# Alignment and feed-forward kernel: early units one block sooner, the last block in halves, shorter seams

## The edit

It has four parts.

1. Early units 9, 10 and 11 stand behind blocks 3, 2 and 1 as before 8, 9 and 10 shifted: unit 8 now follows unit 7 within block 4, behind the borders of its stage. Nothing is expanded behind block 0 any more, and unit 11 is taken by ScalarE and the accumulating DMA like the others, not by VectorE.
2. Block 0's marks are copied and summed in two halves of 32 steps; dummy matmuls (`busy`) stand before the second half and before the last borders.
3. Forward to backward: the last block's choices are mapped in two parts, all but the last 8 steps ahead of the end; the padding of the block before it is done by GpSimd and not VectorE.
4. The first group's first mask is built in two halves of 256 columns; the low part of half of its first mix is made by VectorE; the last tile's value product, its gating and its store go in halves of 256 columns.

```diff
-UNIT_AT = {STAGE_BLOCK[u // B] - 1 - u % B: u for u in range(EARLY)}
+LATER = EARLY - B
+UNIT_AT = {STAGE_BLOCK[u // B] - 1 - u % B: u for u in range(LATER)}
+UNIT_AT.update({STAGE_BLOCK[u // B] - u % B: u for u in range(LATER + 1, EARLY)})
+ENDING = 9
+VALUES = ((7, 0, C),), ((7, 0, C // 2), (5, C // 2, C))
...
+            pool.wait_ge(choice_mapped, NBLK - 1)
+            for b in range(B):
+                q = choice[SEG * b:SEG * b + SEG, 0:TB, 0:W]
+                pool.affine_select(out=q, in_=q, compare_op=ALU.is_ge, fill=UP, base=SKEW * (SEG - 1) - 1,
+                                   pattern=[[-1, TB], [0, W]], channel_multiplier=-SKEW).then_inc(padded, 1)
...
+                lo = 0
+                if k == NBLK - 1:
+                    lo = LEN[k] - TIP
+                    act.wait_ge(fwd_tip, 1)
...
+                if k == 0:
+
+                    act.wait_ge(bwd_half, 1)
+                    act.activation(hist[:, 0, HALF:TB], ring_bytes[:, HALF:TB, 1:W + 1], ACT.Copy).then_inc(hist_half, 1)
+                act.wait_ge(bwd_block, i + 1)
+                m = n if k else HALF
+                act.activation(hist[:, k % 2, 0:m], ring_bytes[:, at:at + m, 1:W + 1], ACT.Copy).then_inc(hist_ready, 1)
...
+                    if B * stage == LATER:
+                        act.wait_ge(early_in_psum, JT * LATER)
+                        for m in range(JT):
+                            take_early(LATER, m)
+                            if m < 3 * UC:
+                                path_part(LATER + 1, m // 3, m % 3)
...
+                for lo, hi in ((0, n),) if k else ((HALF, TB), (0, HALF)):
+                    if lo:
+                        pe.wait_ge(hist_half, 1)
+                    else:
+                        if k == 0:
+                            pe.wait_ge(bwd_ending, 1)
+                            busy(10, 5)
+                        pe.wait_ge(hist_ready, i + 1)
...
+                    if B * STAGE_BLOCK.index(k) == LATER:
+                        early_expand(LATER)
+            busy(16, 5)
             row_counts(len(STAGES) - 1)
-            busy(5, 5)
+            busy(8, 5)
...
-            for a in range(2):
-                k = NBLK - 2 + a
-                rows = choice[:, TB * a:TB * a + LEN[k], 0:W]
-                dve.wait_ge(choice_mapped, k + 1)
+            for lo, hi in ((0, LEN[-1] - TIP), (LEN[-1] - TIP, LEN[-1])):
+                rows = choice[:, at + lo:at + hi, 0:W]
...
-            u = EARLY - 1
-            for m in range(JT):
-                n = JT * UNITS[u][1] + m
-                dve.wait_ge(early_added[m // 4], 16 * (EARLY - B))
-                dve.wait_ge(early_in_psum, JT * u + m + 1)
-                dve.tensor_tensor(acc[:, n], acc[:, n], ps[EBANK[m % 4]][:, :], ALU.add).then_inc(early_taken, 1)
...
-            build(0, 0, 2 * FW)
+            build(0, 0, FW)
             mid(0)
             mid_norm(0)
             border(0)
+            build(0, FW, 2 * FW)
             token_shift(0, 0)
+
+            dve.wait_ge(mix_high, 2)
+            dve.tensor_tensor(xk[1][:, 2:4], mix[:, 2:4], xk[0][:, 2:4].bitcast(FP32), ALU.subtract).then_inc(mix_split, 1)
```

More of the change, by code:

```diff
@@ L28 @@
 RING = 2 * TB
+HALF = TB // 2
+TIP = 8
 RAW = 4
@@ L244, in dtw_ffn_kernel @@
         choice_mapped = sem("choice_mapped")
+        fwd_tip = sem("fwd_tip")
+        tip_below = sem("tip_below")
+        padded = sem("padded")
         choice_written = [sem("choice_written0"), sem("choice_written1")]
@@ L255, in dtw_ffn_kernel @@
         bwd_block = sem("bwd_block")
+        bwd_half = sem("bwd_half")
+        bwd_ending = sem("bwd_ending")
+        hist_half = sem("hist_half")
         hist_ready = sem("hist_ready")
@@ L440, in _ @@
                         sp.dma_start(cun[SEG * b:SEG * b + SEG], skewed(stage, b)).then_inc(cun_loaded, 16)
-            for g in range(FG):
+            for g in range(FG - 1):
                 sp.wait_ge(y_ready, FT * (g + 1))
                 sp.dma_start(out_h[g], acc[:, FT * g:FT * g + FT]).then_inc(y_written, 16)
-            sp.wait_ge(y_written, 16 * FG)
+            for q, lo, hi in ((0, 0, C), (1, 0, C // 2), (1, C // 2, C)):
+                n = NTILE - FT + q
+                sp.wait_ge(y_ready, n + 1 + (lo > 0))
+                sp.dma_start(out_h[FG - 1, :, q, lo:hi], acc[:, n, lo:hi]).then_inc(y_written, 16)
+            sp.wait_ge(y_written, 16 * (FG + 2))
         @block.gpsimd
@@ L539, in _ @@
             load_parts(1)
-            for u in range(EARLY - 1):
+            for u in range(EARLY):
                 if u >= 1:
                     load_parts(u + 1)
+                if u % B == B - 1 and u < LATER:
+                    pool.wait_ge(cun_loaded, 16 * B * (u // B + 2))
                 tile = JT * UNITS[u][1]
@@ L551, in _, with low_mix @@
                                    accum_op=ALU.add).then_inc(early_added[h], 16)
-            load_parts(EARLY)
             load_parts(EARLY + 1)
-            def low_mix(g, m, dst):
-                for h in range(2):
+            def low_mix(g, m, dst, halves=range(2)):
+                for h in halves:
                     n = 4 * g + 2 * m + h
@@ L560, in low_mix @@
                                        dst[0][:, 2 * h:2 * h + 2].bitcast(FP32), ALU.subtract).then_inc(mix_split, 1)
-            low_mix(0, 0, xk)
+            low_mix(0, 0, xk, range(1))
             low_mix(0, 1, xr)
@@ L648, in map_choices @@
             def map_choices(k):
+                lo = 0
+                if k == NBLK - 1:
+                    lo = LEN[k] - TIP
+                    act.wait_ge(fwd_tip, 1)
+                    act.wait_ge(choice_written[k % 2], 16 * (k // 2))
+                    act.activation(choice[:, TB * (k % 2):TB * (k % 2) + lo, 0:W],
+                                   raw[:, TB * (k % RAW):TB * (k % RAW) + lo, :], ACT.Relu, bias=magic[:, 2:3],
+                                   scale=SPREAD).then_inc(tip_below, 1)
                 act.wait_ge(fwd_block, k + 2)
@@ L652, in map_choices @@
                     act.wait_ge(choice_written[k % 2], 16 * (k // 2))
-                act.activation(choice[:, TB * (k % 2):TB * (k % 2) + LEN[k], 0:W],
-                               raw[:, TB * (k % RAW):TB * (k % RAW) + LEN[k], :], ACT.Relu, bias=magic[:, 2:3],
+                act.activation(choice[:, TB * (k % 2) + lo:TB * (k % 2) + LEN[k], 0:W],
+                               raw[:, TB * (k % RAW) + lo:TB * (k % RAW) + LEN[k], :], ACT.Relu, bias=magic[:, 2:3],
                                scale=SPREAD).then_inc(choice_mapped, 1)
@@ L752, in _ @@
                 i, at, n = NBLK - 1 - k, TB * (k % 2), LEN[k]
-                act.wait_ge(bwd_block, i + 1)
                 if i >= 2:
                     act.wait_ge(cnt_in_psum, i - 1)
-                act.activation(hist[:, k % 2, 0:n], ring_bytes[:, at:at + n, 1:W + 1], ACT.Copy).then_inc(hist_ready, 1)
+                if k == 0:
[4 more added lines that the diff above has]
+                act.activation(hist[:, k % 2, 0:m], ring_bytes[:, at:at + m, 1:W + 1], ACT.Copy).then_inc(hist_ready, 1)
                 u = UNIT_AT.get(k)
@@ L775, in _ @@
                     .then_inc(cnt_rounded, 1)
-                if u is not None and u < EARLY - 1:
+                if u is not None:
                     for m in range(JT):
@@ L1002, in _ @@
                 i, at, n = NBLK - 1 - k, TB * (k % 2), LEN[k]
-                pe.wait_ge(hist_ready, i + 1)
                 if i >= 2:
                     pe.wait_ge(cnt_rounded, i - 1)
[L1006 to L1010, removed]
+                for lo, hi in ((0, n),) if k else ((HALF, TB), (0, HALF)):
[6 more added lines that the diff above has]
+                        pe.wait_ge(hist_ready, i + 1)
+                    sums = ps[k % 2][:, 2 * lo:2 * hi].rearrange("p (t q) -> p t q", q=2)
+                    pe.matmul(sums, identb[:, :], beside[:, lo:hi], start=True, stop=False)
+                    for j in range(W):
+                        cells = hist[:, k % 2, lo:hi, j].unsqueeze(2).broadcast_to([P, hi - lo, 2])
+                        last = pe.matmul(sums, identb[:, :], cells, start=False, stop=(j == W - 1))
                 last.then_inc(cnt_in_psum, 1)
@@ L1027, in expand @@
                     for i in range(UC):
-                        pe.wait_ge(late_pm_ready, UC * (b + (n >= 2 * FT)) + i + 1)
+                        pe.wait_ge(late_pm_ready, UC * (b + (n >= FT) + (n >= 2 * FT)) + i + 1)
                         for h in range(2):
@@ L1089, in _ @@
                         pe.wait_ge(rv_ready, n)
-                    product(ps[7][:, :], kact, lambda c: (every, c, slice(t, t + P)),
-                            wT, lambda c: (every, 2, c)).then_inc(v_in_psum, 1)
+                    for bank, lo, hi in VALUES[n == NTILE - 1]:
+                        product(ps[bank][:, lo:hi], kact, lambda c: (every, c, slice(t, t + P)),
```

(36 more changed lines are left out.)

## The computation

```python
# for each of 4 batches: small = ctx, large = layernorm(x)
D = sqrt(max(|a|^2 + |b|^2 - 2 a @ b.T, 0))            # 1024 x 1024
R[i, j] = D[i, j] + min(R[i-1, j], R[i, j-1], R[i-1, j-1])
# backtrack from (1023, 1023) by argmin of (diagonal, up, left)
expanded = zeros.at[j_idx].add(small[i_idx])
x = x + expanded
h = layernorm(x); h_prev = h shifted by one token
xr = mu_r*h + (1-mu_r)*h_prev;  xk = mu_k*h + (1-mu_k)*h_prev
x = x + sigmoid(xr @ W_r) * (square(relu(xk @ W_k)) @ W_v)
```

## The kernel as it stood

| what | before |
| --- | --- |
| device time, median of 3 runs (lowest to highest) | 1397.62 us (1396.16 to 1397.84) |
| profiled execution: its time, its span | 1395.85 us, 1394.0 us |
| VectorE busy, TensorE busy | 91%, 65% of the span |
| last forward step ends, first backward step starts | 675.17 us, 678.97 us |
| last backward step starts (its shuffle ends 1045.12 us) | 1044.76 us |
| VectorE's path copy, first and last end of the first mask build | 1060.27, 1061.09, 1063.17 us |
| first feed-forward matmul, start of steady groups | 1075.64, 1090.44 us |
| a steady group in the chain of waits | 19.4 us |
| counts to DRAM (64 KB) and back (64 KB), issue to landing | 2.4 us, 2.0 us |
| accumulating DMA of half a unit, issue to landing | 7.5 and 11.4 us |
| last matmul ends, last output DMA issued | 1389.3, 1390.86 us |
| granted TensorE clock 1045.12 to 1060.60, 1060.60 to 1090.40 | 0.74, 0.94 |

### Profiler output for the unedited kernel

One profiled execution on the slowest core, in us unless ns is written; L12 is line 12 of the kernel. 1 busy time (PEld: TensorE's weight loads), 2 busy tenths in 40 slices (PEclk: granted clock), 3 DMA queues, 4 the chain that ended last, 5 costly groups with the idle time before them and its releaser, 6 DMA issues.

```text
span 1394.0 us, 20471 instructions
## 1 busy us (share of the span) xinstructions
PE 899.8 (65%) x4225; PEld 642.9 (46%) x4225; DVE 1270.1 (91%) x9593; ACT 593.7 (43%) x891; POOL 188.3 (14%) x222
## 2 busy tenths in 40 slices
PE   6979999736633333333012246456558899999998
PEld 5834343313211111323012235445446788888886
DVE  7989999999999999999999999999995887786673
ACT  4645554324223332111001167565761555565553
POOL 6200000000000000000000000110111344344332
PEclk9989999977866775555555567677678999999999
DMA  9459654545468887447201128968593010010000
GB/s 325 59 98 167 120 134 86 118 74 124 69 145 224 228 226 194 74 75 262 77 18 36 33 54 194 219 149 194 143 204 87 16 61 31 16 61 31 31 31 31
DMA packets 198814, 157.53 MB, mean 113 GB/s; under 512 B 149120, under 2 KB 154240, under 8 KB 195872
## 3 DMA queue, kind: packets, MB, share of 16 engines
q1 hardware_dynamic: 171568, 73.48, 25.4%
q0 software_dynamic: 7760, 40.39, 12.5%
q10 hardware_dynamic: 19360, 42.34, 9.2%
HBM read 80.84 MB, written 52.28 MB: 95 GB/s over the span
## 4 chain that ended last, share of the span: by engine, by line
DVE 69%; PE 23%; SPq 3%; POOL 2%; issue 1%; DMA 1%; ACT 1%; POOLq 0%; DVEq 0%; ACTq 0%
DVE rrow L1168 18%; PE ps L1049 18%; DVE reg_b L1205 15%; DVE reg_b L1209 11%; DVE rrow L1164 10%; DVE reg_b L1172 5%; DVE reg_b L1176 4%; DVE mrow L1161 4%; SPq L356 3%; PE ps L1031 2%; PE ps L1041 1%; PE ps L995 1%; PE ps L901 1%; DMA d_scratch<-reg_b 1%; DMA reg_b<-d_scratch 0%
## 5 line engine op out<-in xcount | busy, mean ns | idle before, releaser
L1205 DVE TENSOR_TENSOR_SCAN reg_b<-reg_b 128x33 fp8e4<-128x33 bf16 x1120 | 324.5, 290 | 1.9
L1168 DVE TENSOR_TENSOR_SCAN rrow<-mrow,rrow,reg_b 128x33 f32<-128x33 f32 x1120 | 319.8, 285 | 0.0
L913 PE MATMUL ps<-reg_a,reg_b 128*128 128x512 f32 x448 | 212.4, 618 | 15.7 <-ACT reg_b L640 14.9
L1161 DVE TENSOR_TENSOR mrow<-rrow 128x32 f32<-128x32 f32 x1120 | 215.6, 193 | 6.0 <-DMA reg_b<-d_scratch 4.9
L1209 DVE STREAM_SHUFFLE reg_b<-reg_b 128x1 bf16<-128x1 bf16 x1120 | 169.3, 151 | 0.0
L1164 DVE STREAM_SHUFFLE rrow<-rrow 128x1 f32<-128x1 f32 x1120 | 169.0, 151 | 0.0
L1007 PE MATMUL ps<-reg_b,identb 128*128 128x128 f16 (+1 forms) x18 | 5.0, 280 | 230.5 <-ACT reg_b L756 230.5
L913 PEld LDWEIGHTS ps<-reg_a,reg_b 128*128 128x128 f32 x448 | 83.3, 196 | 111.0 <-issue 95.1
L653 ACT ACTIVATE reg_b<-reg_b,magic 128x2048 bf16<-128x2048 f16 (+1 forms) x18 | 35.2, 1957 | 211.6 <-DVEq L1160 197.1
L1172 DVE TENSOR_TENSOR reg_b<-rrow 128x64 fp8e5<-128x64 f32 x560 | 113.0, 202 | 0.0
L1176 DVE TENSOR_TENSOR reg_b<-mrow,rrow 128x64 fp8e5<-128x64 f32 x560 | 112.9, 202 | 0.0
(11 more groups left out here) (159 smaller groups left out, 2176.3 us busy)
## 6 DMA issues: line engine op xcount, KB each, us to landing
reg_b<-in_ctx SPq DMA_DIRECT2D x16, 1024.0 KB, 9.2
d_scratch<-reg_b ACTq DMA_DIRECT2D x64, 256.0 KB, 4.7
part_scratch<-halves ACTq DMA_DIRECT2D x32, 512.0 KB, 5.8
slot<-part_scratch POOLq DMA_DIRECT2D x16, 1024.0 KB, 14.3
reg_b<-d_scratch SPq DMA_DIRECT2D x56, 256.0 KB, 7.4
reg_a<-etmp POOLq DMA_DIRECT2D x11, 1024.0 KB, 7.5
reg_a<-reg_b POOLq DMA_DIRECT2D x11, 1024.0 KB, 11.4
choice_scratch<-reg_b ACTq DMA_DIRECT2D x16, 528.0 KB, 5.6
```

The costliest lines, as they stand in the source:

```text
L913: pe.matmul(ps[q % 4][:, :], ctxT[n % 2][:, k, P * b:P * b + P], xnT[:, k, N * b + C * h:N * b + C * h + C], start=(k == 0), stop=False)
L1161: dve.tensor_tensor(mrow[:, r, 0:W], rrow[:, (r - 1) % RR, 1:W + 1], rrow[:, (r - 1) % RR, 0:W], ALU.min).then_inc(dve_step, 1)
L1168: dve.tensor_tensor_scan(rrow[:, r, 1:W + 2], mrow[:, r, :], dring[:, k % 2, t % TB, :], rrow[:, r, 0:1], ALU.min, ALU.add).then_inc(dve_s ...
L1205: dve.tensor_tensor_scan(ring_out[:, t % RING, 1:W + 2], choice[:, t % RING, :], ring[:, (t + 1) % RING, 1:W + 2], ring[:, (t + 1) % RING, ...
```

## Measured

Change in run time: +0.62%.

| what | before | after |
| --- | --- | --- |
| device time, median of 6 runs (lowest to highest) | 1396.89 us (1395.20 to 1399.19) | 1405.55 us (1403.34 to 1408.38) |
| ratio, 95% interval | 1 | 1.0062 (1.0049 to 1.0075) |
| profiled execution: its time, its span | 1395.85 us, 1394.0 us | 1407.99 us, 1406.2 us |

A forecast was written before the change was run, and what follows sets the result against it. Where the change acts, one serial chain of VectorE's steps, and at their seams whatever VectorE waits for, was taken to bound the kernel. Gains of 2.1 + 4.5 + 2.2 + 1.2 = 10.0 us gave 1387.6 us, range 1384.5 to 1391.5.

The forecast's parts named there:

- Forward to backward: Seam between last forward and first backward step: padding and mapping leave VectorE about 1.3 us of work, 2.1 us gained.
- The seam's own term: Forward to backward: 3.43 us of VectorE padding, its second block behind a 1.15 us map, shrinks to about 1.3 us.
- the strongest way to the other side: Forward steps: GpSimd's four padding passes block VectorE for all of some 12 us, about 1399.6 us; slower given 0.04.
- Units moved and the last block halved: Behind the last backward step: expansion that alone hid 2.5 us goes, copy and counts are halved; together 4.5 us gained.
- the DMA's price: Counts' return behind the backward pass: two issues of 0.85 us and a landing of 2.0, landed about 1056.9.
- the allowance of 0.8 us for lateness: Block 0: ScalarE and TensorE late by several us from block 4's second unit, plus ten dummy matmuls; 0.8 us allowed.
- First group: Chain up to 1090.44: half a mask build less and half of GpSimd's work to VectorE, 1.1 us each, 2.2 us gained.
- Half a mask build: First group: half a mask build less on the chain, 1.1 us gained, where build(0) took 2.6.
- VectorE's share of the mix: First group: half of GpSimd's 2.49 us goes to VectorE, 1.1 us gained.
- Tail: Last issue to span's end 3.1 to about 2.5 us, half of two 0.69 us operations less 0.15: 1.2 us gained.

## Afterwards

### Why the prediction was wrong

**The main cause is the four GpSimd passes of the new padding: they cost 8.6 us of the forward walk, four times what they were to gain.** Forecast was 1387.6 us, measured 1405.55 us. With only the padding and mapping at the forward to backward seam changed, the kernel took 1404.05 us beside 1396.47 us, a loss of 7.6 us; with everything but that changed it took 1397.88 us, a loss of 1.4 us that is not clear of noise. The two add up to 9.0 us, and the whole change lost 8.7 us.

**Forward to backward: forecast 2.1 us gained.** The seam's own term was right: from the last forward to the first backward scan 2.07 us, 4.21 us before. The step that failed is that moving the padding to GpSimd took it off VectorE's path. It ran beside the forward steps, and each of its four passes of 2.4 us stretched one VectorE operation with two inputs in SBUF, a minimum or a scan, from 0.2 or 0.3 us to 2.3 or 2.4 us; VectorE's steps depend on one another, so all of that lands on the path. The trace shows no stretched shuffle, but every shuffle there fell where one pass ended and the next began, so it can't tell whether an operation with one input would have run on. The prediction named this stall as the strongest way to the other side, priced it at about 12 us (the passes took 9.67 us) and gave slower 0.04. The evidence was in the profile of the kernel before. In its first group, beside GpSimd's operations, a mask operation took 1.38 us where it takes 0.49 us alone, and the next, which reads two tensors in SBUF, 1.64 us where it takes 0.75 us:

```profile
1084.89 0.75 DVE L1243 SCALAR_TENSOR_TENSOR slot<-iota,path,work 128x512 fp32r<-128x512 f32 x1
1085.67 1.38 DVE L1242 TENSOR_SCALAR work<-iota,path 128x512 bf16<-128x512 f32 x1
1087.09 1.64 DVE L1243 SCALAR_TENSOR_TENSOR slot<-iota,path,work 128x512 fp32r<-128x512 f32 x1
...
1085.03 1.74 POOL L568 TENSOR_TENSOR kact_low<-reg_b,kact_high 128x512 fp32r<-128x512 f32 x1 [4.08 <-ACT kact_high L848]
1086.84 1.33 POOL L568 TENSOR_TENSOR kact_low<-work,kact_high 128x512 fp32r<-128x512 f32 x1
```

That was a reason to put the stall in the sum. The Trainium skill, page "SBUF — State Buffer", section "Who interferes with whom", says that a VectorE instruction with two SBUF inputs contends with a GpSimd instruction that reads SBUF, that the port pair they share is an exclusive lock, and that the order of issue decides who blocks. The trace agrees on the block: the stretched operations end within 0.06 us of the passes, and 8.56 of the passes' 9.67 us are lost. On the order it shows less: two passes started 0.10 and 0.04 us ahead of the minima that they held, the other two within 0.01 us of the scans.

**Units moved and the last block halved: forecast 4.5 us gained.** A unit is 256 context rows of one batch, which TensorE expands and a DMA adds to x; the borders are the path's borders, from the last block's counts, for which the feed-forward stage waits. These parts alone lost 3.4 us (1399.91 us beside 1396.47 us). The copy and the counts did shrink, to 1.06 and 1.99 us. Three steps failed. First, the DMA's price: the counts' trip through DRAM was priced from the trace before, where the DMA share was 0.18 while their write was under way. With the last unit out of the way sooner, GpSimd's queue also issued its next 1 MB load sooner, 8 us ahead of the counts' write instead of 8 us behind it, and the wait for the 64 KB write grew from 2.0 us to 6.0 us, at a DMA share of 0.61. With the padding left as before and that load held back until the counts were in, the kernel took 1392.41 us, and 1397.88 us without the hold: of what was lost behind the backward pass this is the largest part, and it is the one term of it that a run isolates (in the two profiles 3.3 us of the difference stand behind the first backward scan). Second, the allowance of 0.8 us for lateness: ScalarE stood 1.6 to 2.8 us in front of the last unit's second half until an accumulating store of the unit before landed, so the first half's marks were copied late, and the dummy matmuls, which queue behind them, kept TensorE from counts that were ready: by 2.8 us in the kernel with the held load, by 0.5 us in the changed kernel. Third, the clock: TensorE, idle for 6.9 us while it waited for the counts, came back at a granted clock of 0.53, about the lower of its two levels (1.2 of 2.4 GHz), and again at 0.50 ahead of the second group; eight dummy matmuls took 3.57 us where they take 1.89 us at the full clock, and the second group's products 18.12 us where 16.64 is usual. With the load held, the clock was 1.00 in the stretch behind the borders. How much of the spread between executions the clock makes was not isolated: the kernel with the padding alone, whose first group is as before, also shows 17.22 us for those products.

**First group: forecast 2.2 us gained.** The mechanism was right, the size off by half: from the copy of the borders to the second group 29.13 us with the load held, 30.17 us before, so 1.0 us. Half a mask build saves 0.8 us and not 1.1 (four operations of 256 columns take 1.8 us, four of 512 take 2.6), its second half sticks out by 0.5 us behind the transposes it was to hide under, and VectorE's share of the mix, priced by halving GpSimd's 2.5 us, took 1.0 us and waited 0.8 us for ScalarE: 0.7 us gained and not 1.1. In the changed kernel, at the lower clock, this stretch lost 2.4 us.

**Tail: forecast 1.2 us gained.** Right: from the second group's products to the end 302.10 us with the load held, 303.56 before, so 1.5 us. In the changed kernel (303.53 us) the slow second group ate it.

**Range and chances.** The range began 3 us under the point and ended 4 us over it, and held only errors of size, not a term left out. The stall was priced above the whole expected gain of 10.0 us, with a row beside it that showed one; 0.04 for slower was not what the rows bore out.

### What to carry to other kernels

Work moved to GpSimd is not free where it blocks VectorE: beside a serial chain of VectorE operations with two SBUF inputs, count the full length of each GpSimd pass as added to the chain (here 8.56 of 9.67 us were). When a unit of work is pulled forward, list what its end releases as well: here a 1 MB load that had been waiting its turn ran into the one small write that the next stage needed, and one wait put it back. A transfer's time from a trace holds for the traffic it had there.

### What the runs showed that was not expected

- A GpSimd pass over 32 partitions of 2048 bf16 values takes 2.37 us, and four of them, one for each group of 32 partitions, 9.67 us. The stall is their sum; whether one pass over all 128 partitions would be shorter was not run.
- The stall leaves no wait in the profile. The scans' busy time rose from 319.8 to 324.6 us and the minima's from 215.6 to 220.5 us, 9.7 us in sum, and the idle time ahead of them did not grow.
- A 64 KB write was waited for between 1.3 and 6.0 us in six profiles, by what else was in flight. From its issue to the issue of the counts' return the DMA share was 0.18 in the three where the wait was 1.3 to 2.2 us, and 0.54 to 0.61 where the 1 MB load was issued ahead of it and the wait was 2.8 to 6.0 us. The share ahead of the write does not tell them apart: it was 0.99 in the 3.9 us ahead of it in the kernel before.
